# Image 0's gather table is stored by channel groups of 128 partitions, and the taps' sums lie in PSUM

## The edit

In the head the layout of a step is changed: the four rows now lie interleaved over the partitions (partition = 4 x + a in place of 32 a + x), so that a row of the table is stored by one DMA for each channel group from 128 partitions, in place of one for each of the four image rows from 32. The first step is done on all 128 partitions, with zeros where there is no row. The bias products go ahead of the first group sums, into columns of the same PSUM bank that don't meet; a square root on a spare cell stands ahead of the first one needed. In the phases the taps' sums are kept in two halves of the PSUM bank `po`, which the products by pixel also use, and ScalarE writes its Silu of them to SBUF; `indices` stands between the two pairs of taps instead of behind the gate. Left out below are the waits whose count is renamed from QUARTERS to GROUPS (both 4) and the columns of the group sums.

```diff
         whole = room[:, 0:CT * NPIX].rearrange("p (c n) -> p c n", c=CT)
-        by_step = whole.rearrange("p c (a r x j) -> p r c j a x", a=QUARTERS, r=QROWS, j=XRUN)
+        by_step = whole.rearrange("p c (a r x j) -> p r c j x a", a=QUARTERS, r=QROWS, j=XRUN)
         at = PT * SLOTS * RUN + KT * WIN
...
 
+
+        def tap_sum(m):
+
+            return po[:, m % 2 * 256:m % 2 * 256 + CHUNK]
+
         def bank_of(g, q, c):
...
                 sp.wait_ge(s_near, STEPROWS - r)
-                if r == QROWS - 1:
-                    sp.wait_ge(s_edge, 1)
-                else:
+                if r < QROWS - 1:
                     sp.wait_ge(s_above, QROWS - 1 - r)
-                for a in range(QUARTERS):
-                    part = slice(a * XGROUPS, (a + 1) * XGROUPS)
-                    row = a * QROWS + r
-                    dst = (tables[0][W:, :].rearrange("(g n) c -> g n c", g=GROUPS)[:, row * W:(row + 1) * W, :]
-                           .rearrange("g (x j) c -> x g (j c)", j=XRUN))
-                    src = pairs[slot_of(r)][part].rearrange("p g j h c -> p g (j h c)")
+                for g in range(GROUPS):
+                    dst = (tables[0][W:, :].rearrange("(g a r x j) c -> g r x a (j c)", g=GROUPS, a=QUARTERS, r=QROWS,
+                                                      j=XRUN)[g, r])
+                    src = pairs[slot_of(r)][:, g, :, :, :].rearrange("p j h c -> p (j h c)")
                     sp.dma_start(dst, src).then_inc(s_pair_out[slot_of(r)], 16)
...
 
+                if i == 0:
+                    act.wait_ge(s_edge, 1)
                 if i > 1:
                     act.wait_ge(s_pix, i - 1)
                 r = STEPROWS - 1 - i
                 for c in range(CT):
-                    dst = xs[i % 2][:, c, :].rearrange("p (j a x) -> p j a x", j=XRUN, a=QUARTERS)
+                    dst = xs[i % 2][:, c, :].rearrange("p (j x a) -> p j x a", j=XRUN, a=QUARTERS)
                     if r < QROWS:
                         src = by_step[:, r, c, :, :, :]
                     else:
-                        dst, src = dst[:, :, 0:QUARTERS - 1, :], by_step[:, 0, c, :, 1:QUARTERS, :]
+                        dst, src = dst[:, :, :, 0:QUARTERS - 1], by_step[:, 0, c, :, :, 1:QUARTERS]
                     a = act.activation(dst, src, ACT.Identity, bias=held.coefs[:, 1, c:c + 1],
...
             act.wait_ge(s_eps, 1)
+            act.activation(std[:, NORMS * CT - 1:], held.eps[:], ACT.Sqrt, bias=held.eps[:, 0:1])
             act.wait_ge(s_var0, 1)
...
                         for m in range(MT):
-                            act.wait_ge(s_u, START + MT * c + m + 1)
-                            act.activation(u[:, m, :], u[:, m, :], ACT.Silu, bias=held.cb[:, m:m + 1]
+                            act.wait_ge(s_u, START + MT * c + m // 2 * 2 + 2)
+                            act.wait_ge(s_ops, START + c)
+                            act.activation(u[:, m, :], tap_sum(m), ACT.Silu, bias=held.cb[:, m:m + 1]
                                            ).then_inc(s_us, 1)
...
 
-                n = P if i else P - XGROUPS
                 pe.wait_ge(s_xs, i + 1)
                 if i > 1:
                     pe.wait_ge(s_near, i - 1)
                 for j in range(XRUN):
                     for c in range(CT):
-                        mm = pe.matmul(by_pixel[i % 2][j // 2][0:n, (j % 2) * C:(j % 2 + 1) * C],
-                                       xs[i % 2][:, c, j * P:j * P + n], held.wi[:, c, :],
+                        mm = pe.matmul(by_pixel[i % 2][j // 2][:, (j % 2) * C:(j % 2 + 1) * C],
+                                       xs[i % 2][:, c, j * P:(j + 1) * P], held.wi[:, c, :],
                                        start=c == 0, stop=c == CT - 1)
                 mm.then_inc(s_pix, 1)
 
             def biases():
 
                 pe.wait_ge(s_folded, 16 * len(FOLDED))
-                pe.wait_ge(s_coef0, 1)
                 for g in range(CT):
...
 
+            biases()
             pe.wait_ge(s_const, 16 * len(CONSTS))
             group_sums(FIRST, 1, pwt)
             nat_product(0)
             for i in range(STEPROWS):
                 step_product(i)
-                if i == 3:
-                    biases()
                 if i == OFF_AT:
...
             dve.memset(ywin[:, :, 0:W], 0.0).then_inc(s_edge0, 1)
-            dve.memset(pairs[slot_of(QROWS - 1)][P - XGROUPS:P, :, :, 1, :].rearrange("p g j c -> p (g j) c"), 0.0
-                       ).then_inc(s_edge, 1)
+            dve.memset(xs[0], 0.0).then_inc(s_edge, 1)
...
                 r = STEPROWS - 1 - i
-                n, half, r = (P, 0, r) if i else (P - XGROUPS, 1, r - 1)
+                half, r = (0, r) if i else (1, r - 1)
                 dve.wait_ge(s_pix, i + 1)
                 if stores_before(r):
-                    dve.wait_ge(s_pair_out[slot_of(r)], 16 * QUARTERS * stores_before(r))
+                    dve.wait_ge(s_pair_out[slot_of(r)], 16 * GROUPS * stores_before(r))
                 if r + SLOTS_PAIR < QROWS:
                     dve.wait_ge(s_above, QROWS - SLOTS_PAIR - r)
-                banks, dst = by_pixel[i % 2], pairs[slot_of(r)][0:n, :, :, half, :]
-                brow = held.brow[0:n, :].rearrange("p (g c) -> p g c", g=GROUPS)
+                banks, dst = by_pixel[i % 2], pairs[slot_of(r)][:, :, :, half, :]
+                brow = held.brow[:].rearrange("p (g c) -> p g c", g=GROUPS)
                 dve.tensor_tensor(dst[:, :, 0:2, :].rearrange("p g j c -> p j g c"),
-                                  banks[0][0:n, :].rearrange("p (j g c) -> p j g c", j=2, g=GROUPS),
-                                  bc(brow.unsqueeze(1), [n, 2, GROUPS, CG]), ALU.add)
-                dve.tensor_tensor(dst[:, :, 2, :], banks[1][0:n, 0:C].rearrange("p (g c) -> p g c", g=GROUPS),
+                                  banks[0][:].rearrange("p (j g c) -> p j g c", j=2, g=GROUPS),
+                                  bc(brow.unsqueeze(1), [P, 2, GROUPS, CG]), ALU.add)
+                dve.tensor_tensor(dst[:, :, 2, :], banks[1][:, 0:C].rearrange("p (g c) -> p g c", g=GROUPS),
                                   brow, ALU.add).then_inc(s_near, 1)
...
                             dve.wait_ge(s_xb, START + MT * c + m + 1)
-                            dve.wait_ge(s_ops, START + c)
-                            dve.tensor_scalar(u[:, m, :], src, held.cw[:, m, j:j + 1], None, ALU.mult
+                            if m < 2:
+                                dve.wait_ge(s_ob, START + c)
+                            else:
+                                dve.wait_ge(s_us, START + MT * c + 2)
+                            dve.tensor_scalar(tap_sum(m), src, held.cw[:, m, j:j + 1], None, ALU.mult
                                               ).then_inc(s_tap, 1)
                         else:
                             before_it = HALO * ms[0] + 2 * (HALO - 1 - j) + m % 2 + 1
                             dve.wait_ge(s_tap, START + HALO * MT * c + before_it)
-                            dve.scalar_tensor_tensor(out=u[:, m, :], in0=src, scalar=held.cw[:, m, j:j + 1],
-                                                     in1=u[:, m, :], op0=ALU.mult, op1=ALU.add
+                            dve.scalar_tensor_tensor(out=tap_sum(m), in0=src, scalar=held.cw[:, m, j:j + 1],
+                                                     in1=tap_sum(m), op0=ALU.mult, op1=ALU.add
                                                      ).then_inc(s_tap if j else s_u, 1)
...
                     if before:
+                        if after:
+                            dve.wait_ge(s_yp, START + a + 1)
                         taps(c, (0, 1))
+                    indices(n + 1, g)
+                    if g:
+                        next_block(n + 1)
+                    if before:
                         taps(c, (2, 3))
                         dve.wait_ge(s_u, START + MT * (c + 1))
                         dve.tensor_copy(xb[:, :, 0:HALO], xb[:, :, CHUNK:CHUNK + HALO]).then_inc(s_hal, 1)
                         gate(c)
-                    indices(n + 1, g)
-                    if g:
-                        next_block(n + 1)
```

More of the change, by code:

```diff
@@ L580, in _ @@
                 if stores_before(r - 1):
-                    pool.wait_ge(s_pair_out[slot_of(r - 1)], 16 * QUARTERS * stores_before(r - 1))
+                    pool.wait_ge(s_pair_out[slot_of(r - 1)], 16 * GROUPS * stores_before(r - 1))
                 pool.tensor_copy(pairs[slot_of(r - 1)][:, :, :, 1, :].rearrange("p g j c -> p (g j) c"),
@@ L589, in _ @@
             for k in range(SLOTS_PAIR):
-                pool.wait_ge(s_pair_out[k], 16 * QUARTERS * QROWS // SLOTS_PAIR)
+                pool.wait_ge(s_pair_out[k], 16 * GROUPS * QROWS // SLOTS_PAIR)
             pool.sem_inc(s_gate, 1)
@@ L666, in nat_out @@
                 if k > 0:
-                    act.wait_ge(s_pair_out[SLOTS_PAIR - k], 16 * QUARTERS * QROWS // SLOTS_PAIR)
```

(7 more changed lines are left out.)

## The computation

```python
# layer 0: 1x1 product, then per group of 64 channels (4 groups)
x = conv1x1(gn(x0), w_init) + b_init
offsets = conv3x3(x[g], w_off[g]) + b_off[g]            # 18 per pixel
sampled = bilinear(x[g], grid + taps3x3 + offsets)      # 9 samples, 4 corners each
h = depthwise3x3(sampled, w_dw[g]) + b_dw[g]
x1 = x0 + concat(h @ w_pw[g] + b_pw[g])
# layer 1
xb, z = split(gn(x1) @ W_in.T)                          # 512 + 512
u = silu(causal_conv4_along_pixels(xb, conv_w) + conv_b)
out = x1 + (4 * u * silu(z)) @ W_out.T
```

## Where the time went without the edit

| | before |
|---|---|
| median of 3 runs | 13672.88 us |
| profiled execution: time, span | 13678.51 us, 13676.8 us |
| busy: PE, DVE, ACT, POOL | 72%, 72%, 18%, 72% |
| gathers issued (POOL) | 10368 |
| first gather starts at | 138.60 us |
| mean DMA rate over the span | 129 GB/s |

### Its profile

The page is one execution under the profiler, slowest core; times in us unless marked ns, Lnnn a source line. Parts: engine busy times, 40 slices in busy tenths (PEclk is TensorE's granted clock), DMA queues, the critical chain, the costliest instruction groups (busy, mean ns, idle before and its releaser), DMA issues. The chain is left out here.

```text
span 13676.8 us, 156799 instructions
## 1 busy us (share of the span) xinstructions
PE 9877.9 (72%) x53635; PEld 5842.4 (43%) x53635; DVE 9865.5 (72%) x8962; ACT 2455.8 (18%) x5377; POOL 9899.7 (72%) x10419
## 2 busy tenths in 40 slices
PE   5666666666777777777777777777777676767779
PEld 3333333333444444444444444444444444444447
DVE  6666666666777777777777777777777777777765
ACT  2111111111111111111111111111111111111124
POOL 5777777777777777777777777777777777777740
PEclk8888888878888888888888888888888888888889
DMA  6444444444444444444444444444433333333321
GB/s 208 137 139 137 139 139 140 139 134 131 132 133 131 133 131 133 131 133 131 130 131 133 131 133 131 133 130 135 130 122 119 121 119 121 119 121 119 122 79 44
DMA packets 1048590, 1761.23 MB, mean 129 GB/s; under 512 B 425040, under 2 KB 687536, under 8 KB 1048368
## 3 DMA queue, kind: packets, MB, share of 16 engines
q0 software_dynamic: 500352, 1369.06, 32.6%
q1 hardware_dynamic: 466480, 324.39, 8.2%
q10 hardware_dynamic: 81664, 66.54, 1.5%
HBM read 1569.15 MB, written 190.05 MB: 129 GB/s over the span
## 5 line engine op out<-in xcount | busy, mean ns | idle before, releaser
L610 POOL DMA_INDIRECT b_room<-table,b_idx x10368 | 9855.2, 951 | 3198.4 <-issue 3182.9
L856 PE MATMUL b_pcv<-b_room,held_wf 128*64 128x380 f32 (+1 forms) x28416 | 4503.2, 478 | 0.0
L1142 DVE TENSOR_TENSOR b_room<-b_room,b_pwt 128x4608 f32<-128x4608 f32 x576 | 2852.3, 4952 | 1442.6 <-DMA b_room<-table,b_idx 1369.6
L856 PEld LDWEIGHTS b_pcv<-b_room,held_wf 128*64 128x64 f32 x28416 | 2000.5, 137 | 2478.3 <-issue 2477.5
L1147 DVE TENSOR_REDUCE b_samp<-b_room 128x1152 f32<-128x4608 f32 x288 | 2344.7, 8141 | 35.5
L1147 DVE TENSOR_REDUCE b_spare<-b_room 128x1152 f32<-128x4608 f32 x288 | 2338.9, 8121 | 35.8
L631 ACT ACTIVATE b_room<-b_ptr 128x384 f32<-128x384 f32 x1728 | 809.8, 490 | 8426.0 <-PE b_ptr L840 8382.8
L840 PE MATMUL b_ptr<-held_ident,b_samp 128*128 128x128 f32 x2592 | 502.4, 335 | 1888.2 <-DVE b_samp L1147 1816.3
L840 PE MATMUL b_ptr<-held_ident,b_spare 128*128 128x128 f32 x2592 | 525.0, 347 | 1740.8 <-DVE b_spare L1147 1696.4
L840 PEld LDWEIGHTS b_ptr<-held_ident,b_samp 128*128 128x128 f32 x2592 | 346.3, 168 | 2069.2 <-issue 1877.4
L850 PE MATMUL b_pcv<-b_room,held_wf 128*128 128x380 f32 (+2 forms) x3552 | 1205.4, 495 | 18.5 <-issue 13.8
(11 more groups left out here) (136 smaller groups left out, 5860.4 us busy)
## 6 DMA issues: line engine op xcount, KB each, us to landing
b_room<-table,b_idx POOLq DMA_INDIRECT x10368
b_ywin<-y_t SPq DMA_DIRECT2D x96, 576.0 KB, 5.2
table<-b_yp SPq DMA_DIRECT2D x576, 96.0 KB, 2.8
b_side<-x_t SPq DMA_DIRECT2D x281, 192.0 KB, 3.8
b_xres<-x_t SPq DMA_DIRECT2D x192, 192.0 KB
x_t<-b_x SPq DMA_DIRECT2D x192, 192.0 KB, 2.0
b_xx<-x_t SPq DMA_DIRECT2D x144, 192.0 KB
y_t<-b_ych ACTq DMA_DIRECT2D x144, 192.0 KB, 2.9
```

The lines of the kernel that those rows point to most:

```text
L610: pool.indirect_dma_start(out=corners[q][:, t, :], out_offset=None, in_=rows, in_offset=bass.IndirectOffsetOnAxis(ap=idx[g][:, q, t:t + 1] ...
L856: mm = pe.matmul(dst[h * CG:(h + 1) * CG, :, cols], held.wf[:, g, 4 * h + j, 3 * dy + dx, :], src, start=False, stop=a == len(order) - 1 a ...
L1142: dve.tensor_tensor(v, v, bc(wt[g][:, q, :, :, :].rearrange("p t x y -> p (t x y)").unsqueeze(2), [P, 4 * SLOTS, CG]), ALU.mult).then_inc( ...
```

## Timing with the edit

Change in run time: -0.28%.

The changed kernel has a median of 13634.38 us (13631.63 to 13638.9, 9 runs), the kernel before 13672.88 us beside it (13669.0 to 13678.6, 9 runs). That is 38.5 us less, a ratio of 0.9972 with a 95% interval of 0.9962 to 0.9982. The profiled execution took 13634.15 us, with a span of 13632.5 us.

A forecast was written before the change was run, and what follows sets the result against it. The prediction took GpSimd's issue of the gathers to bound the kernel. Head 4 us, stores 8 us and taps 10 us summed to 22 us off 13,673 us, so 13,651 us, range 13,625 to 13,672.

The forecast's parts named there:

- What bounds the kernel: All four images: GpSimd issuing 10368 gathers, 951 ns busy each with 0.30 us between, about 12,980 us, number untouched.
- the term that was mis-sized: the taps: Images 1 to 3: VectorE's tap writes to SBUF partly lengthen gathers (27 us in all); sums in PSUM give back 10 us.
- No cost from PSUM operands: Phases: VectorE has over 10 us of slack in 67.6 us, so slower PSUM operands and new waits cost nothing.
- The head as a whole: Stage ahead of the first gather at 138.6 us: net 4 us from the chain and steps, 8 us from the stores.
- The layout term: Head's table stores: taking their source from 128 partitions instead of 32 shrinks the backlog, 8 us (0 to 13).
- The term of the biases and the square root: Head: table load of 1.28 us and some 4.8 us of bias products go, 2.4 us put back; net about 4 us.
- The way to slower that I named: Head: ScalarE's four-element reads or scattered stores slow each of 25 steps over 1 us, giving 13,700 us; slower 0.05.

## Review

### Why the prediction was right, and where its terms were off

- **The outcome.** I forecast 13,651 us with a range of 13,625 to 13,672, and gave 0.59 to a change within 0.2%. Measured were 13634.38 against 13672.88 us, 38.5 us or 0.28% faster. The range held the time and the direction was right, but the likeliest class was not the one that came.
- **What bounds the kernel: right.** GpSimd issues 10368 gathers one behind the other, 0.95 us each and 0.30 us between. The gain was won ahead of the first gather (8.6 us in the trace) and between the first and the last (35.3 us, as the gathers got shorter); the 501 us behind the last gather's start stayed (0.3 us less). The trace's sum is 44.3 us, as it compares an execution of 13634.15 us with one of 13678.51 us: from its first to its last gather image 0, beside which no taps run, is 2.7 us shorter too, and images 1 to 3 are 27 us shorter beyond that. (A slip in the forecast's working: 10368 gathers at 951 ns and 0.30 us each are 12,970 us, not 12,980.)
- **The main cause, and the term that was mis-sized: the taps.** I guessed that VectorE's writing of the taps to SBUF disturbs GpSimd, and put 10 us on sums kept in PSUM. With the sums alone put back into SBUF the kernel took 13664.25 us, so that their place is worth 29.1 us, three times my term. Two things made it small. I read the whole disturbance as 27 us from one window of 1000 us; over the whole trace of the kernel before, the gathers of images 1 to 3 took 35.1 us more than three times those of image 0. And I took it that about a third would go, where most went: 8.0 us are left in the changed kernel, and the gathers over 0.965 us fell from 522 to 165 of 7776.
- **What about the taps did it: my guess named the wrong side.** It is not the writing but the sums with two sources in SBUF. Before the change 317 of the 581 gathers that ran beside such a sum took more than 0.965 us, and 0 of the 6378 that ran beside no taps, gate or indices. In the changed kernel 623 gathers ran beside the taps alone and none took longer. With every multiplication's result in PSUM but eight of the twelve sums of a phase on two SBUF sources the kernel took 13664.26 us, the whole 30 us back; in its trace 139 gathers ran beside a sum that writes SBUF but has one source in PSUM, and no such sum with two, and none of them was longer. The Trainium skill, SBUF — State Buffer, in "Who interferes with whom", says that a VectorE instruction with two SBUF inputs contends with a GpSimd instruction that reads SBUF. The runs agree as far as they go: a gather reads its indices from SBUF, and it was held up beside such sums (1.00 to 1.04 us in place of 0.95 in the phase shown) and no longer when one source lay in PSUM.
- **The times of single operations don't add up, as the timing shifts.** Four sums with two SBUF sources added to each phase of the changed kernel cost 20.2 us, four multiplications from SBUF to SBUF 5.6 us. Of the gathers' added time in these two traces 9.9 us lie beside the added sums and 1.6 us beside the multiplications. The rest is mostly beside the gate (VectorE's product of the taps' result and the other branch, both in SBUF), whose operands didn't change: 19.5 us with the sums and 10.2 us with the multiplications, against 8.4 us in the changed kernel. So 20.2 us is not the price of the sums by themselves. The same section of the skill says that `tensor_scalar` can enter a two-port mode and then contends with GpSimd; no run here shows the mode, and 30 of 409 gathers beside the added multiplications took more than 0.965 us.
- **No cost from PSUM operands: right.** The multiplications rose from 338 to 419 ns and the sums hardly changed (410 and 416 ns). From 3400 to 6600 us VectorE is busy for 2401 of 3200 us before and 2420 after, so it has slack to take that up.
- **The order of VectorE's work: missed.** I gave nothing to the indices standing between the taps. With them behind the gate again and the sums in PSUM the kernel took 13639.84 us, 4.7 us worse. Why is open; with the sums in SBUF the new order is worth at most some 1.5 us.
- **The head as a whole: 12 us forecast, 8.6 measured, and the parts fell otherwise.** The layout term was right: I had 8 us for stores that take their source from 128 partitions in place of 32, and with the old layout of steps and stores put back the first gather started 7.7 us later and the kernel took 6.4 us more. A store of 192 KB landed 2.3 us after its issue in place of 3.4, and the last twelve were issued over 8.38 us in place of 10.59. The Trainium skill, SBUF — State Buffer, in '"Can I just issue two DMAs to hit both halves?"', says that only a transfer which spans all 128 partitions reaches all 16 ports; the landing times agree in direction, and no run here counts ports.
- **The term of the biases and the square root, 4 us forecast: wrong by itself.** It gave 1.2 us by the middle of the steps. The steps gained 3.95 us, not the 4.8 that I had added up: the first of them starts 2.77 us later than before (45.76 against 42.99), the one behind the old place of the bias products 1.18 us earlier. The products in their new place cost 3.6 us in place of 2.4, so that the first coefficients are done 2.3 us later, in spite of the table load of 1.28 us that had gone; another 0.46 us went in the product behind them, for no reason that the runs show. Of the 3.95 us, 1.79 are TensorE's clock, which I had not looked at: right behind the bias products, each of one column, the granted clock of the kernel before was 0.50 (1.2 GHz) from 56 to 59 us, and so the next step took 4.54 us in place of 2.75; in the changed kernel it stayed at 1.00 (2.4 GHz).
- **The end of the head: the stores set its pace.** Near 110 us VectorE's bias addition starts 1.2 us earlier than before, and with the old layout 0.8 us. The last four steps then take 10.4 us with the new stores, 11.6 before and 12.0 with the old layout. In these two GpSimd's copies wait 10.9 and 11.5 us for stores to free their buffers, in the changed kernel not at all. So the last addition ended at 120.6 us in place of 123.0, but at 122.5 with the old layout, and there the first gather came only 0.9 us earlier.
- **The way to slower that I named did not come.** ScalarE's reads with four elements innermost did get slower, 1077 ns in place of 913 in the steps, 0.3 us for the two of a step. ScalarE had been idle some 0.85 us in a step, and the steps kept their 2.59 us.

### What to carry to other kernels

Where GpSimd's issue of gathers bounds a kernel, look at the durations of the single gathers beside VectorE's work, not at VectorE's busy share: one gather in fifteen (522 of 7776) took up to 0.24 us longer, which showed in no wait, and the taps' part of that was worth 29 us. Give VectorE's operations with two tensor sources one of them in PSUM; here an accumulator in a bank that other products also use cost nothing. Before trusting the price of one added operation, look whether it has moved another one against the gathers. And a short stage that ends in stores ends with them: moving the bias products and the square root brought 0.9 us until the stores themselves were made faster.

### What was not expected of the hardware

- The price of disturbance isn't additive. Four sums with two SBUF sources added to a phase cost 20.2 us over 144 phases, 35 ns each; eight of them in the chain of taps cost 31.0 us, 27 ns each, and all twelve with the multiplications 29.1 us. Part of the reason is that unchanged operations move against the gathers: beside the gate the gathers' excess was 8.4 us in the changed kernel, 12.4 with all sums in SBUF and 19.5 with the four sums added.
- Only some of the gathers beside an operation with two SBUF sources are held up: 317 of 581 beside the taps' sums before the change, 92 of 547 beside the four added sums. What decides which of them was not found.
- The work on two SBUF sources is not slowed in a way that shows on VectorE: six sums took 2.06 us in SBUF and 2.04 us with PSUM. Only the gathers tell of it, by 0.05 to 0.09 us each in the phase shown.
- A gather beside the computation of indices can still take 1.04 us after the change. These rows of the changed kernel's timeline show one; the operation of the second row has two sources in SBUF and writes PSUM:

```profile
8149.39 1.04 POOL L611 DMA_INDIRECT b_room<-table,b_idx  x1 [0.30 <-issue]
...
8149.77 0.46 DVE L1120 TENSOR_TENSOR b_pwt<-b_w 128x108 f32<-128x108 f32 x2
```
